# The down projection of a gated FFN by Strassen's seven products of token-tile pairs

## What was changed

Two token tiles (2p, 2p+1) and the two halves of the inner and of the output columns make 2x2 blocks, and Strassen's scheme forms the product of such matrices from seven block products. The Pool engine makes three weight sums (W1, W7, W6) and VectorE two differences, in place, in WD; VectorE makes the seven h operands of a pair in `blk`, casts of landed h among them. A product is 16 matmuls of 128x128 by 128x512. The down projection of pair p comes after tile 2p+7, and those of pairs 4 to 7 follow each other at the end. Outputs leave in quarters (128 tokens x 512 columns), through two small buffers `atl`. h goes to DRAM (`h_scr`) once rounded, and the transposes read it from there. The sum of |down weights| is taken from slabs loaded in the FFN's first part, where these were converted before, and the down weights are loaded again, rounded and clipped in tiles 4 to 6, in the memory where h of tiles 2 and 3 lay. The code is cut to its core:

```diff
-    SPLIT = ([(0, 9)] * 5 + [(4, 5)] * 5 + [(2, 7)] * 2 + [(2, 6)] * 2 +
+    SPLIT = ([(0, 9)] * 4 + [(0, 4)] + [(4, 3)] * 5 + [(2, 3)] + [(2, 2)] * 3 +
              [(2, 0), (8, 0), (6, 0)])
     EARLY = 12
     PIECE0 = [sum(a + c for c, a in SPLIT[:t]) for t in range(NT + 2)]
     ABS0 = [sum(a for c, a in SPLIT[:t]) for t in range(NT + 2)]
     CNV0 = [sum(c for c, a in SPLIT[:t]) for t in range(NT + 2)]
-    assert ABS0[NT - 1] == 96 and CNV0[NT + 1] == 32 + EARLY
+    assert ABS0[NT - 1] == 64 and CNV0[NT + 1] == 32 + EARLY
...
+    def down_chunk(m):
+
+        return m // 2 + 16 * (m % 2)
+
+    def down_pieces(t, nt):
+
+        n = (t - GRP) * 8 + nt
+        if n < 4:
+            return range(0)
+        first = {4: lambda i: 2 * (i - 4), 5: lambda i: 8 + (3 * i + 1) // 2,
+                 6: lambda i: 20 + (3 * i + 1) // 2}.get(t)
+        if first is None:
+            return range(0)
+        return range(first(nt), first(nt + 1))
+
+    def blk_set(p):
+
+        return 1 if p in (5, 7) else 0
+
+    def set_turn(p):
+        return {5: 0, 6: 5, 7: 1}.get(p, p)
+
+    def LANDS(p):
+
+        a, b = 2 * p, 2 * p + 1
+        return ((0, (a, 0)), (1, (b, 2048)), (5, (a, 2048)), (6, (b, 0)))
+
+    def quarter(n):
+
+        p, i = divmod(n, 4)
+        return ((2 * p, 1), (2 * p + 1, 0), (2 * p, 0), (2 * p + 1, 1))[i]
+
+    def d_banks(p):
+
+        return 4 + 3 * p % 4, 4 + (3 * p + 1) % 4, 4 + (3 * p + 2) % 4
+
+    def bias(e, n):
+        half = quarter(n)[1]
+        e.wait_ge(fin_in[n % 2], 16 * (n // 2 + 1))
+        e.tensor_tensor(out=atl[:, n % 2, :], in0=atl[:, n % 2, :],
+                        in1=outb[:, 512 * half:512 * half + 512],
+                        op=Alu.add).then_inc(fin_bias, 1)
...
+        def load_down(m):
+            if m >= NDS:
+                e.wait_ge(wdc_clip, m - NDS + 1)
+            e.dma_start(out=dslab[:, m % NDS, :],
+                        in_=half_slab(2, down_chunk(m))
+                        ).then_inc(dslab_in[m % NDS], 16)
+
+        def land(p):
+
+            if p == 0:
+                e.wait_ge(wdc_clip, 32)
+            elif p == 5:
+                e.wait_ge(u_mm, 8 * NT)
+            elif p == 6 or p == 7:
+                e.wait_ge(d_mm, 7 * (p - 1))
+            else:
+                e.wait_ge(d_mm, 7 * p)
+            for i, (t, c) in LANDS(p):
+                e.wait_ge(h_out[h_slot(t)],
+                          H_OUT0 + 80 * (h_turn(t) + 1))
+                for j in range(2):
+                    e.dma_start_transpose(
+                        out=blk[blk_set(p)][:, i, 8 * j:8 * j + 8,
+                                            :].bitcast(I16),
+                        in_=h_scr[t, :, c + 1024 * j:c + 1024 * j + 1024]
+                    ).then_inc(landed[blk_set(p)][i], 16)
+
+        def load_atl(n):
+            t, half = quarter(n)
+            if n >= 2:
+                e.wait_ge(y_out[n % 2], 16 * (n // 2))
+            e.dma_start(out=atl[:, n % 2, :],
+                        in_=attn_scr[t, :, 512 * half:512 * half + 512]
+                        ).then_inc(fin_in[n % 2], 16)
...
+        e.wait_ge(h_out[2], H_OUT0 + 80)
+        e.wait_ge(h_out[3], H_OUT0 + 80)
+        for m in range(27):
+            load_down(m)
         load_xq(7)
-        for t in range(GRP, NT):
-            if t + 4 < NT:
-                load_xq(t + 4)
-            load_atl(t - GRP)
-            turn_h(t - 2)
-        load_atl(NT - 4)
-        turn_h(NT - 2)
-        load_atl(NT - 3)
-        turn_h(NT - 1)
-        load_atl(NT - 2)
-        load_atl(NT - 1)
+        for m in range(27, 32):
+            load_down(m)
+        load_xq(8)
+        load_atl(0)
+        load_atl(1)
+        land(0)
+        load_xq(9)
+        for p in range(4):
+            for t in (2 * p + 10, 2 * p + 11):
+                if t < NT:
+                    load_xq(t)
+                if t % 2 == 0:
+                    load_atl(4 * p + 2)
+                    load_atl(4 * p + 3)
+                    land(p + 1)
+            load_atl(4 * p + 4)
+            load_atl(4 * p + 5)
+        land(5)
+        for p in range(4, 8):
+            load_atl(4 * p + 2)
+            load_atl(4 * p + 3)
+            if p < 6:
+                land(p + 2)
+            if p < 7:
+                load_atl(4 * p + 4)
+                load_atl(4 * p + 5)
...
+        def round_down(m):
+            buf = dslab[:, m % NDS, :]
+            e.wait_ge(dslab_in[m % NDS], DSLAB0 + 16 * (m // NDS + 1))
+            e.wait_ge(w_scale, 3)
             e.activation(out=slab_ints(buf), in_=buf, func=AFT.Copy,
-                         scale=wsc[:, m:m + 1]).then_inc(slab_round, 1)
-
-        def round_h(t, g):
-            if g == 0:
+                         scale=wsc[:, 2:3]).then_inc(wdc_round, 1)
+
+        def round_h(n):
+            t, part = divmod(n, 5)
+            if part == 0:
                 e.wait_ge(hs_ready, t + 1)
-            e.activation(out=h_ints(t, g).rearrange("p (a n) -> p a n", a=2),
-                         in_=H[:, 2 * g:2 * g + 2, t % 4, :],
-                         func=AFT.Copy, scale=sh_t[:, t % 8:t % 8 + 1]
+            e.activation(out=h_ints(t, part), in_=h_part(t, part),
+                         func=AFT.Copy, scale=sh_t[:, t:t + 1]
                          ).then_inc(hround, 1)
+            if part >= 1 or 0 < t < GRP:
+                store_h(n - 1)
+
+        def store_h(n):
+            t, part = divmod(n, 5)
+            e.wait_ge(hround, n + 1)
+            e.dma_start(out=h_scr[t, :, H_COLS[part][0]:H_COLS[part][1]],
+                        in_=h_ints(t, part)).then_inc(h_out[h_slot(t)], 16)
+
+        def keep_m4(p):
+            b, c, a = d_banks(p)
+            e.wait_ge(d_mm, 7 * p + 2)
+            if p >= 1:
+                e.wait_ge(q_done, 4 * p)
+            e.copy(zt_a[:, :], pb[c][:, :]).then_inc(m4_kept, 1)
...
+                if t > GRP and nt == 5:
+                    store_h(5 * t - 1)
+                for m in down_pieces(t, nt):
+                    round_down(m)
+            if t >= 7 and t % 2 == 1 and t < NT - 1:
+                keep_m4((t - 7) // 2)
+        for part in range(5):
+            round_h(5 * (NT - 1) + part)
+        store_h(5 * NT - 1)
+        for p in range(4, 8):
+            keep_m4(p)
+        for s in range(4):
+            e.wait_ge(h_out[s], H_OUT0 + 80 * (7 if s < 2 else 1))
...
+        def differences(k):
+
+            e.wait_ge(sums_done, 3 * k + 3)
+            e.tensor_tensor(out=WD[:, k, 512:1024], in0=WD[:, k, 512:1024],
+                            in1=WD[:, 16 + k, 512:1024], op=Alu.subtract,
+                            saturate=False)
+            e.tensor_tensor(out=WD[:, 16 + k, 0:512],
+                            in0=WD[:, 16 + k, 0:512], in1=WD[:, k, 0:512],
+                            op=Alu.subtract, saturate=False
+                            ).then_inc(diff_done, 1)
+
+        def block(p, op):
+            B = blk[blk_set(p)]
+            L = landed[blk_set(p)]
+            n = {i: LANDED0[blk_set(p)][i] + 32 * (set_turn(p) + 1)
+                 for i in (0, 1, 5, 6)}
+
+            def v(i):
+                return B[:, i, :, :].rearrange("p a n -> p (a n)")
+
+            def raw(i):
+                return v(i).bitcast(I16)
+
+            if op == 0:
+                e.wait_ge(L[0], n[0])
+                inst = e.tensor_copy(v(0), raw(0))
+            elif op == 1:
+                e.wait_ge(L[1], n[1])
+                inst = e.tensor_copy(v(1), raw(1))
+            elif op == 2:
+                e.wait_ge(bl_done, 7 * p + 2)
+                inst = e.tensor_tensor(out=v(2), in0=v(0), in1=v(1),
+                                       op=Alu.add)
+            elif op == 3:
+                e.wait_ge(L[5], n[5])
+                inst = e.tensor_tensor(out=v(3), in0=v(0), in1=raw(5),
+                                       op=Alu.add)
+            elif op == 4:
+                e.wait_ge(L[6], n[6])
+                inst = e.tensor_tensor(out=v(4), in0=raw(6), in1=v(1),
+                                       op=Alu.add)
+            elif op == 5:
+                e.wait_ge(bl_done, 7 * p + 4)
+                inst = e.tensor_tensor(out=v(5), in0=v(1), in1=raw(5),
+                                       op=Alu.subtract)
+            else:
+                e.wait_ge(bl_done, 7 * p + 5)
+                inst = e.tensor_tensor(out=v(6), in0=v(0), in1=raw(6),
+                                       op=Alu.subtract)
+            inst.then_inc(bl_done, 1)
...
+        def out_quarter(p, i, src):
+            n = 4 * p + i
+            t, half = quarter(n)
+            e.wait_ge(fin_bias, n + 1)
             e.scalar_tensor_tensor(
-                out=atl[:, :], in0=down_banks(k),
-                scalar=dsc_t[:, k % 8:k % 8 + 1], in1=atl[:, :],
-                op0=Alu.mult, op1=Alu.add).then_inc(fin_done, 1)
+                out=atl[:, n % 2, :], in0=src, scalar=dsc2[:, t % 2:t % 2 + 1],
```

(207 more changed lines are left out.)

176 lines of the change are left out of this document (89 added, 87 removed).

## The program it belongs to

```python
def _weight_quant(w):
    scale = 1.0 / jnp.clip(jnp.mean(jnp.abs(w)), 1e-05)
    wq = jnp.clip(jnp.round(w * scale), -1.0, 1.0) / scale
    return w + jax.lax.stop_gradient(wq - w)

def _act_quant(x):
    scale = 127.0 / jnp.clip(jnp.max(jnp.abs(x), axis=-1, keepdims=True), 1e-05)
    xq = jnp.clip(jnp.round(x * scale), -128.0, 127.0) / scale
    return x + jax.lax.stop_gradient(xq - x)

def _bitlinear(x, w):
    return jnp.einsum('bsi,oi->bso', _act_quant(x), _weight_quant(w))
...
gate = jax.nn.silu(_bitlinear(x, w_gate))
up = _bitlinear(x, w_up)
return _bitlinear(gate * up, w_down)
...
x = x + _L0_attn_ref(xn, ...) + _L0_ffn_ref(xn, L0_ffn_w_gate, L0_ffn_w_up, L0_ffn_w_down)
```

## The kernel as it stood

| measured | value |
| --- | --- |
| time, median of 3 runs | 1234.56 us (1229.09 to 1312.27) |
| the profiled execution's own time | 1235.41 us |
| its span, slowest core (7) | 1233.8 us |
| spans of the 8 cores | 1222.4 to 1233.8 us |
| busy over the span: PE, DVE, ACT, POOL | 88%, 56%, 47%, 16% |
| chain that ended last: PE, DVE, DMA | 68%, 10%, 7% |
| PE busy, 200 to 500 us (attention loop) | 90, 90 and 87 us of each 100 |
| ACT busy, the same stretches | 70, 75 and 70 us |
| PE busy, 580 to 680 us (FFN, weights arriving) | 91.5 us, DMA share 0.96 to 0.98 until 660 us |
| PE busy, 700 to 1200 us | 100 us of each 100, granted clock 1.00 |
| start of one down matmul to the next, in the chain | 0.216 us (55 of them in 11.88 us) |
| SyncE queue, issue of one transpose of 1024 columns | 1.26 us |
| ScalarE, absolute value of a slab, with sum | 1.06 us, and 0.20 us for reading the sum |
| VectorE, final scaling of a tile | 1.28 us |
| ScalarE, silu of 128x512 | 0.68 us |

### Its profile

How to read it: one execution, slowest core, us unless ns; L and a number is a source line. 1 busy time by engine, 2 the same in 40 slices (tenths; PEclk the granted TensorE clock), 3 DMA queues, 4 the chain that set the end, 5 groups by cost and what they waited for, 6 DMA issues and landing times.

```text
span 1233.8 us, 21387 instructions; the slowest of 8 cores (1222.4 to 1233.8 us)
## 1 busy us (share of the span) xinstructions
PE 1081.0 (88%) x7172; PEld 580.4 (47%) x7172; DVE 696.6 (56%) x1367; ACT 585.9 (47%) x960; POOL 198.5 (16%) x193
## 2 busy tenths in 40 slices
PE   1445778898898898787998999999999999999997
PEld 0222556666666656543433444444444444444443
DVE  5797667778888877774766433243324333423321
ACT  2876357767777776475888421132113211321300
POOL 1388212112111211210000000000000000000021
PEclk9767889999999999898999999999999999999999
DMA  9999798887889887657997223122213230222073
GB/s 216 270 245 226 118 253 234 250 251 230 240 221 273 224 250 226 176 156 215 282 278 200 74 52 77 40 64 52 77 34 71 52 81 15 68 69 52 18 152 104
DMA packets 122859, 190.73 MB, mean 155 GB/s; under 512 B 74496, under 2 KB 76800, under 8 KB 122752
## 3 DMA queue, kind: packets, MB, share of 16 engines
q1 hardware_dynamic: 108912, 157.90, 47.2%
q0 software_dynamic: 11536, 27.27, 9.3%
q10 hardware_dynamic: 2304, 4.20, 0.9%
HBM read 162.07 MB, written 20.97 MB: 148 GB/s over the span
## 4 chain that ended last, share of the span: by engine, by line
PE 68%; DVE 10%; DMA 7%; issue 6%; ACT 4%; SPq 3%; DVEq 1%; ACTq 0%; PEldq 0%; POOL 0%; PEld 0%; POOLq 0%
PE psum L955 14%; PE psum L957 14%; PE psum L1810 9%; PE psum L1807 9%; PE psum L320 5%; PE psum L1202 4%; PE psum L311 4%; DMA slab<-wd_l 3%; DMA slab<-wu_l 2%; DVE psum L1262 2%; ACT slab L1701 2%; SPq L439 2%; DMA xb<-x_own 2%; PE psum L1067 1%; PE psum L1075 1%
## 5 line engine op out<-in xcount | busy, mean ns | idle before, releaser
L955 PE MATMUL psum<-WG,XQ 128*128 128x512 fp8e4 x1024 | 391.3, 382 | 16.3 <-DVE H L979 11.0
L957 PE MATMUL psum<-WU,XQ 128*128 128x512 fp8e4 x1024 | 391.1, 382 | 0.0
L979 DVE SCALAR_TENSOR_TENSOR H<-psum,usc,sg_sb 128x512 f32<-128x512 f32 x128 | 96.0, 750 | 303.1 <-ACT sg_sb L968 303.1
L968 ACT ACTIVATE sg_sb<-psum,gsc 128x512 f32<-128x512 f32 x128 | 87.2, 682 | 369.9 <-PE psum L955 368.0
L1807 PE MATMUL psum<-WD,xh 128*128 128x512 fp8e4 x512 | 194.0, 379 | 0.0
L1810 PE MATMUL psum<-WD,xh 128*128 128x512 fp8e4 x512 | 194.0, 379 | 0.0
L955 PEld LDWEIGHTS psum<-WG,XQ 128*128 128x128 bf16 x1024 | 100.7, 98 | 144.2 <-issue 26.8
L957 PEld LDWEIGHTS psum<-WU,XQ 128*128 128x128 bf16 x1024 | 100.7, 98 | 120.8 <-issue 3.5
L311 PE MATMUL psum<-XN,Wqkv 128*128 128x256 bf16 (+1 forms) x1088 | 124.6, 271 | 2.5 <-DVE lsf L1400 1.4
L311 PEld LDWEIGHTS psum<-XN,Wqkv 128*128 128x128 bf16 x1088 | 102.5, 99 | 15.8 <-issue 4.7
L1542 ACT ACTIVATE P<-psum,smax 128x128 bf16<-128x128 f32 x256 | 73.0, 370 | 51.5 <-DVE smax L1267 51.5
(11 more groups left out here) (183 smaller groups left out, 1408.2 us busy)
## 6 DMA issues: line engine op xcount, KB each, us to landing
slabA<-wg_l SPq DMA_DIRECT2D x36, 512.0 KB, 8.7
slab<-wd_l SPq DMA_DIRECT2D x32, 512.0 KB, 6.4
slabA<-wu_l SPq DMA_DIRECT2D x24, 512.0 KB, 8.0
slabA<-wd_l SPq DMA_DIRECT2D x20, 512.0 KB, 9.3
slab<-wu_l SPq DMA_DIRECT2D x20, 512.0 KB, 7.7
slabB<-wg_l SPq DMA_DIRECT2D x19, 512.0 KB, 8.6
xb<-x_own SPq DMA_DIRECT2D x16, 512.0 KB, 17.7
xb<-x_other SPq DMA_DIRECT2D x16, 512.0 KB, 12.6
```

What stands on the lines that cost most here:

```text
L955: gi = e.matmul(bg[:, :], XQ[:, t % 4, kk, :], WG[:, nt, kk, :], start=(kk == 0), stop=(kk == 7))
L957: ui = e.matmul(bu[:, :], XQ[:, t % 4, kk, :], WU[:, nt, kk, :], start=(kk == 0), stop=(kk == 7))
L968: e.activation(out=sg_sb[:, i % 2, :], in_=pb[i % 2][:, :], func=AFT.Silu, scale=gsc[:, t:t + 1]).then_inc(silu_ready, 1)
L979: e.scalar_tensor_tensor(out=hp, in0=pb[2 + i % 2][:, :], scalar=usc[:, t:t + 1], in1=sg_sb[:, i % 2, :], op0=Alu.mult, op1=Alu.mult).then ...
```

## Expected

The prediction took TensorE to set the pace from 700 to 1200 us, busy without a gap. Its terms, -27.6 - 8 + 11 + 15 + 1, gave about -9 us, hence 1225 us, range 1207 to 1244 us.

## On the chip

Run time went up by 3.7%.

The kernel after the change took 1279.26 us (median of 4 runs, 1274.9 to 1283.11), the kernel before 1233.99 us beside it. The ratio is 1.0367, 95% interval 1.0341 to 1.0393: slower by 45 us. The slowest core of the profiled execution spans 1280.3 us; the eight cores lie between 1257.0 and 1280.3 us, twice as far apart as before, and their mean went from 1226.8 to 1267.5 us. A median here is over all runs of a kernel and a ratio over its fast ones alone: in a few runs the cores of one die show a lower granted clock than the others and a longer span.

What follows compares the result with a forecast made beforehand.

Steps and rivals of the forecast that it cites:

- 128 fewer matmuls give back 27.6 us: Down projection: 896 matmuls instead of 1024, starting 0.216 us apart on TensorE, save 27.6 us.
- The absolute sums leaving the attention loop give 8 us: Attention loop: 32 absolute sums of about 1.26 us leave ScalarE; 8 us of TensorE's 23.7 us softmax wait gained.
- The second coming of the down weights costs 11 us: Tiles 4 to 6: ScalarE's 32 added roundings of 1.43 us and its wait for the first slab cost 11 us.
- The late first slab: Tiles 4 to 6: the first slab starts only once tiles 2 and 3 are stored, so ScalarE stands about 10 us.
- The tail costs 15 us: Last four pairs: serial store, reload and bias take 6.8 us a quarter against TensorE's 6.05, transposes worsen it; 15 us.
- The middle pairs cost 1 us: Middle pairs: waits for the last output quarter cost 1 us.
- The case for a slower kernel: Quarter chain at 9 us, Pool sums delaying differences: 35 us more in tail, 25 before first pair; 1285 us; over 2% slower 0.08.

## Looking back

### Why the prediction was wrong

The prediction was 1225 us with a range of 1207 to 1244 us, a small gain inside 2%; the kernel took 1279.26 us. What failed is the size of two terms of its sum: 15 us for the tail, where 36 us were lost on core 1, and 11 us for the down weights arriving in tiles 4 to 7, where 33 us were. Two smaller terms failed too, the attention loop and the middle pairs.

**The main cause of the slowdown is the way out of the down projection, not its arithmetic.** The down projection of a pair of token tiles leaves in four quarters through two small buffers of attention rows. Store, reload and bias of successive quarters run in one serial chain, 6.3 us a quarter where TensorE needs 6.05, and the transposes of the next pair's h stand ahead of a reload on SyncE's queue and ahead of VectorE's work. With only the order on the Pool engine's queue changed (behind each store the bias of the next quarter, not of the one after it), the kernel took 1255.0 us instead of 1279.3; with a reload put ahead of the transposes as well 1251.2, a step that the times alone don't separate from noise; with the last two pairs' transposes left out as well 1240.8. That is 38 us, where the kernel got slower by 45 and the change had added some 73 in all (45 + 27.6). The last of these edits leaves work out, and whether its 10 us are VectorE's wait for turned h or the reload behind the transposes isn't told apart.

The second cause is that the Pool engine's weight sums hold VectorE up in tiles 4 to 7: with the sums alone left out the kernel took 1266.8 us (14 us less by the ratios to the kernel before, 1.0251 after 1.0367), and it took 16 to 17 us less when they were left out on top of the other edits.

Point by point:

- *128 fewer matmuls give back 27.6 us.* Held. TensorE had 896 down matmuls at the same step of 0.216 us, and with the weight sums and the last transposes left out and the queue order changed the kernel took 1224.2 us, 0.992 of the kernel before.
- *The absolute sums leaving the attention loop give 8 us.* Wrong in size. ScalarE's busy time from 200 to 500 us fell from 70, 75 and 70 us to 65, 65 and 55 us of each 100, but TensorE's wait for the softmax was 25.5 us after 23.7 before, and the FFN's first matmul started at 532.7 us in the mean of the cores against 534.2. The gain was under 2 us. A wait for an engine was taken as a wait for its load, though ScalarE was 25 to 30% idle there already; what does set that wait was not tried.
- *The second coming of the down weights costs 11 us.* Wrong in size. On core 1 the FFN until the first down product (tiles 0 to 7 and the wait for the first block of h operands) misses 47 us against 14 before, so it cost 33 us. The late first slab was foreseen and measured (TensorE stands 8.4 us). What the sum left out is VectorE: the differences of the weights were not priced in it. The second difference of each slab pair took 1.54 us beside the Pool engine's sums instead of 0.68, and a clip 0.99 us instead of 0.69; without the sums TensorE missed 12 us in tiles 4 to 7 instead of 32. The Trainium skill, "SBUF — State Buffer", section "Who interferes with whom", says that a VectorE instruction with two SBUF inputs contends with a GpSimd instruction that reads SBUF, and that one with at most one SBUF input outside the 2-port modes does not. The trace agrees for the differences, with two SBUF inputs: begun while a sum of the Pool engine (GpSimd) ran, one took 1.58 us, and 0.68 us without the sums, while the gating multiplication, which reads PSUM and one SBUF tile, kept 0.74 us. The clip reads one SBUF tile and took up to 1.59 us beside a sum; whether it ran in a 2-port mode no row shows.
- *The tail costs 15 us.* The mechanism was right and its step nearly so: 6.8 us a quarter was estimated, 6.3 us measured. The size was not: the last four pairs missed 29 us and the end took 7 us longer, 36 us in all. The 15 us counted the transposes at 1.26 us each as a small addition; eight of them took 14 to 15 us of the queue with the reload behind them, at 1.2 to 3.2 us each. And the block for the next pair sits in VectorE's program between a product and its output, so VectorE stood for transposed h while TensorE waited for the quarter (7, 5 and 4 us in three lines even with the better order).
- *The middle pairs cost 1 us.* On core 1 tiles 8 to 15 with pairs 0 to 3 missed 12 us, and 2 us once the order on the Pool engine's queue was changed.
- *The case for a slower kernel* stood at 1285 us, through a step of 9 us a quarter (35 us more in the tail) and sums that hold back the differences (25 us more). That the time landed near it is in part luck. The weights' term was near, 22 us more than in the sum, though no instruction of VectorE waited for a sum: it ran longer. The tail's was not, 21 us more, and by another share: the step was short, the transposes long. The rest came from the attention loop and the middle pairs.

A lower granted clock is part of the bill: 0.92 over the last pairs, after waits of up to 5.6 us, against 1.00 for the same 448 matmuls when the transposes were out. It is inside the 29 us, and it went with the waits.

### What to carry to other kernels

Fewer matmuls are worth their time only if what hangs on each block (operands made, results drained) fits in the time that is left. Write the round of every buffer on the way out as a sum of landings, in the order in which each queue holds them, and compare it with the pace of the engine that it feeds; two buffers served by one in-order queue can still be one chain. Before work is put on the Pool engine, look at what VectorE does in the same microseconds: here its differences, which read two SBUF tiles, and its clips could take more than twice their time beside a Pool sum.

### What was not expected of the hardware

- VectorE's clip of a 128x1024 int16 slab and its 128x512 fp8 difference each take 0.68 us alone and up to 1.59 and 1.75 us beside a Pool operation; the difference looked at stood until the Pool sum that ran at its start was through. The Pool operations stretch too: the same sum takes 1.09 to 1.54 us.
- Halving a transfer from 512 to 256 KB shortened its landing by little: 3.5 to 3.4 us for the reload, 3.0 to 2.4 us for the store.
- Transposes out of DRAM, 1024 columns each, held SyncE's queue for 1.22 to 4.40 us (median 1.35) and landed after 5.6 us; out of SBUF, issued in fours and not in eights, the medians were 1.26 and 3.3 us.
